# Picking two experts a token on the logits, one scan with restarts, tables made at the start

**Profile.** How to read it: one execution, slowest core, us unless ns; L and a number is a source line. 1 busy time by engine, 2 the same in 40 slices (tenths; PEclk the granted TensorE clock), 3 DMA queues, 4 the chain that set the end, 5 groups by cost and what they waited for, 6 DMA issues and landing times. The chain is left out here.

```text
span 1187.5 us, 33720 instructions
## 1 busy us (share of the span) xinstructions
PE 1004.0 (85%) x10838; PEld 713.3 (60%) x10961; DVE 848.0 (71%) x2718; ACT 698.7 (59%) x1452; POOL 533.5 (45%) x548
## 2 busy tenths in 40 slices
PE   2878988999889999866988943999999999999960
PEld 1445555555555555533555532799999999988850
DVE  5778888888888888898767143855555555798736
ACT  1177777777787777754666442555555556555530
POOL 1134444434444444425788672466643333344422
PEclk9989999999999999987889555999999999999995
DMA  4923332233432233304144241122221111344224
GB/s 108 356 77 95 101 109 73 67 92 101 110 89 70 81 102 101 103 17 113 50 120 121 106 126 41 50 71 71 71 57 49 45 49 47 107 138 121 75 71 124
DMA packets 103327, 109.08 MB, mean 92 GB/s; under 512 B 15441, under 2 KB 84305, under 8 KB 103217
## 3 DMA queue, kind: packets, MB, share of 16 engines
q1 hardware_dynamic: 93616, 88.86, 26.3%
q0 software_dynamic: 8640, 17.97, 4.6%
q10 hardware_dynamic: 960, 0.79, 0.2%
HBM read 58.25 MB, written 44.33 MB: 86 GB/s over the span
## 5 line engine op out<-in xcount | busy, mean ns | idle before, releaser
L849 ACT ACTIVATE probs<-t_bank 128x512 f32<-128x512 f32 x256 | 153.0, 597 | 163.2 <-PE t_bank L706 109.1
L963 DVE TENSOR_REDUCE partial_max<-s_bank 128x4 f32<-128x512 f32 x256 | 176.5, 689 | 99.4 <-PE s_bank L712 97.7
L1345 POOL DMA_INDIRECT y_rows<-y_out,y_row x142 | 138.6, 976 | 195.2 <-ACT y_out L1468 187.7
L629 POOL TENSOR_SCALAR_AFFINE_SELECT probs<-probs 128x1024 f32<-128x1024 f32 x128 | 139.5, 1095 | 181.3 <-ACT probs L849 180.7
L706 PE MATMUL t_bank<-arena 51*128 51x128 bf16 (+2 forms) x1792 | 211.0, 252 | 0.4 <-ACT probs L849 0.2
L768 PE MATMUL c_bank<-probs,v_aug 128*32 128x128 f32 (+2 forms) x3584 | 192.9, 343 | 5.0 <-POOL probs L629 4.9
L971 DVE TENSOR_REDUCE partial_max<-s_bank 128x4 f32<-128x512 f32 x256 | 174.3, 681 | 0.0
L1519 PEld LDWEIGHTS y_bank<-arena,h_t 128*128 128x128 f32 x1136 | 147.4, 191 | 17.8 <-issue 6.4
L1468 ACT ACTIVATE y_out<-y_bank,y_weight 128x128 f32<-128x128 f32 x142 | 52.2, 367 | 173.1 <-PE y_bank L1519 169.5
L852 ACT ACTIVATE probs<-t_bank 128x512 f32<-128x512 f32 x256 | 152.6, 596 | 0.0
L1519 PE MATMUL y_bank<-arena,h_t 128*128 x1136 | 150.6, 275 | 2.3 <-ACT h_t L1474 1.5
(11 more groups left out here) (167 smaller groups left out, 1795.3 us busy)
## 6 DMA issues: line engine op xcount, KB each, us to landing
parts<-part SPq DMA_DIRECT2D x96, 128.0 KB, 2.4
arena<-parts SPq DMA_DIRECT2D x128, 96.0 KB
x_in<-x_slots SPq DMA_DIRECT2D x142, 66.0 KB
x_slots<-probs SPq DMA_DIRECT2D x16, 528.0 KB, 6.1
arena<-parts SPq DMA_DIRECT2D x128, 64.0 KB
picks<-y_rows SPq DMA_DIRECT2D x32, 256.0 KB
x_t<-in_x_t SPq DMA_DIRECT2D x16, 256.0 KB, 2.9
arena<-parts SPq DMA_DIRECT2D x128, 32.0 KB
```

Of the source, the lines that this page charges most:

```text
L629: pool.affine_select(out=blocks, in_=blocks, compare_op=ALU.is_ge, fill=0.0, base=0, pattern=[[0, PAIR * NT], [1, P]], channel_multiplier= ...
L849: act.activation(diagonal, t_bank[0][:], ACT.Exp, scale=SCALE).then_inc(t_taken[0], 1)
L963: nc.vector.tensor_reduce(partial_max[:, half, at, DIAG_CELL::CELLS], s_bank[0][:].rearrange("p (n c) -> p n c", n=NT), AX.X, ALU.max).the ...
L1345: pool.indirect_dma_start(out=y_rows, out_offset=bass.IndirectOffsetOnAxis(ap=y_row[:, t.block(-3):t.block(-3) + 1], axis=0), in_=y_out[t. ...
```

**Starting point.**

- time, median of 3 (lowest to highest): 1181.49 us (1179.75 to 1182.5)
- time of the profiled execution: 1189.56 us
- its span: 1187.5 us
- mean granted TensorE clock: 0.928
- busy TensorE, VectorE, ScalarE, GpSimd: 1004.0, 848.0, 698.7, 533.5 us

**Task.**

```python
logits = x @ gate_w + gate_b                      # [8192, 8]
probs = softmax(logits)
top_w, top_idx = top_k(probs, 2)
top_w = top_w / sum(top_w)
combine = zeros(T, 8); combine[t, top_idx[t]] = top_w[t]
h = silu(einsum('td,edf->tef', x, w1)) * einsum('td,edf->tef', x, w3)
out = einsum('ted,te->td', einsum('tef,efd->ted', h, w2), combine)
x = layernorm(x + out)
```

**Patch.** Both experts are picked on the logits less their maximum instead of on probabilities. The first expert's rank is found where that difference is zero; it is then masked with a large negative number and the second maximum, `below`, is taken. The weights are 1/(1+exp(below)) and exp(below)/(1+exp(below)), so ScalarE takes one exponential a token instead of eight. The eight running sums become one over all experts; the factor table `in_expert`, made by GpSimd at the start, is zero at each expert's first tile and one elsewhere. Four conversions of number tables move from the routing turn to the last slots before the first full turn. Stages are spread over slots and steps anew.

```diff
--- before.py
+++ after.py
@@ -54,7 +54,7 @@
 PERIOD = 6
 FIRST_STEPS = 8
 
-ROUTING_STEPS = {-1: (0,), 0: (1, 2), 1: (3, 4), 2: (5, 6), 3: (7, 8), 4: (9,), 5: (10,), 6: (11, 12), 7: (13, 14)}
+ROUTING_STEPS = {-1: (0, 1), 0: (2, 3), 1: (4,), 2: (5, 6), 3: (7,), 4: (9,), 5: (10,), 6: (11, 12), 7: (13, 14)}
 TILES_STEP, RANKS_STEP = 4, 6
 CG = 4
 
@@ -62,7 +62,7 @@
 ROW_COL, FIRST_COL, WEIGHT_COL = D, D + 1, D + 2
 XC = WEIGHT_COL + TOP_K
 ZERO_COLS = 8 * XC
-ROUTING_SLOTS = {0: (0,), 1: (1, 2), 2: (3, 4), 3: (5, 6), 4: (7, 8), 7: (10,), 10: (12,), 11: (13,), 12: (14,)}
+ROUTING_SLOTS = {0: (0,), 1: (1,), 2: (2, 3), 3: (4,), 4: (5, 6), 7: (10,), 8: (7,), 10: (12,), 11: (13,), 12: (14,)}
 SCATTER_SLOT = 12
 SCATTERS = ((2, 1), (2, 1), (2, 1), (1, 1), (1, 1))
 
@@ -197,9 +197,11 @@
         self.ones_row = sb("ones_row", [P, most])
         self.wide = {n: sb(n, [P, most, E], dt) for n, dt in (("prob", F32), ("match", F32), ("one_hot1", BF16), ("one_hot2", BF16))}
         self.chosen = sb("chosen", [P, most, E], BF16)
-        self.tile_sum = sb("tile_sum", [P, E, most])
-        self.tile_end = sb("tile_end", [P, E, most])
-        self.thin = {n: sb(n, [P, most]) for n in ("top", "total", "inverse", "first_rank", "prob1", "prob2")}
+        self.tile_sum = sb("tile_sum", [P, E * most])
+        self.tile_end = sb("tile_end", [P, E * most])
+
+        self.in_expert = [sb(f"in_expert{c}", [P, E * n]) for c, (_, n) in enumerate(self.chunks)]
+        self.thin = {n: sb(n, [P, most]) for n in ("top", "total", "inverse", "first_rank", "below", "exp_below")}
         self.slot = [sb(f"slot{k}", [P, self.tiles], I32) for k in range(TOP_K)]
         self.few = {n: sb(n, [P, E]) for n in ("filled", "ends", "starts")}
         self.few_i = sb("few_i", [P, E], I32)
@@ -213,8 +215,9 @@
         self.zeroed = sem("zeroed")
         self.made = sem("routing_made")
         self.iota_made = sem("iota_made")
+        self.firsts_made = sem("firsts_made")
         self.linked = sem("linked")
-        self.logits_shifted = sem("logits_shifted")
+        self.second_found = sem("second_found")
         self.exp_done = sem("exp_done")
         self.chosen_made = sem("chosen_made")
         self.slots_made = sem("slots_made")
@@ -263,7 +266,11 @@
         pool.memset(self.earlier[:], 1.0).then_inc(self.made, 1)
         pool.memset(self.ones16[:], 1.0).then_inc(self.made, 1)
         pool.memset(self.ones_row[:], 1.0).then_inc(self.made, 1)
-        pool.wait_ge(self.made, 3)
+        for x in self.in_expert:
+            pool.memset(x[:], 1.0).then_inc(self.made, 1)
+        pool.wait_ge(self.made, 5)
+        for x, (_, n) in zip(self.in_expert, self.chunks):
+            pool.memset(x[:, 0::n], 0.0).then_inc(self.firsts_made, 1)
         pool.affine_select(out=self.earlier[:], in_=self.earlier[:], compare_op=ALU.is_ge, fill=0.0, base=-1,
                            pattern=[[1, P]], channel_multiplier=-1).then_inc(self.made, 1)
 
@@ -283,13 +290,29 @@
 
     def exponentials(self, act, c):
         n = self.chunks[c][1]
-        act.wait_ge(self.logits_shifted, c + 1)
-        act.activation(self.wide["prob"][:, 0:n, :], self.wide["match"][:, 0:n, :], ACT.Exp).then_inc(self.exp_done, 1)
+        act.wait_ge(self.second_found, c + 1)
+        act.activation(self.thin["exp_below"][:, 0:n], self.thin["below"][:, 0:n], ACT.Exp).then_inc(self.exp_done, 1)
+
+    def tables(self, dve):
+
+        v = self.nc.vector
+
+        def link(ins):
+            self.links += 1
+            ins.then_inc(self.linked, 1)
+
+        dve.wait_ge(self.iota_made, 4)
+        dve.wait_ge(self.firsts_made, 2)
+        link(v.tensor_copy(self.x1[:, :, ROW_COL], self.row_i[:]))
+        link(v.tensor_copy(self.spare[:], self.spare_i[:]))
+        link(v.tensor_copy(self.rank[:], self.iota_i[:]))
+        link(v.tensor_copy(self.block_no[:], self.block_i[:]))
+        dve.wait_ge(self.linked, self.links)
 
     def count_tiles(self, pe, c, bank):
 
         n = self.chunks[c][1]
-        pe.wait_ge(self.made, 4)
+        pe.wait_ge(self.made, 6)
         pe.wait_ge(self.chosen_made, c + 1)
         return pe.matmul(bank[:, 0:n * E], self.ones16[:], self.chosen[:, 0:n, :].rearrange("p n e -> p (n e)"), start=True, stop=True)
 
@@ -313,58 +336,46 @@
         t0, n = self.chunks[c]
         nb = self.blocks[c]
         prob, match, one_hot1, one_hot2 = (self.wide[x][:, 0:n, :] for x in ("prob", "match", "one_hot1", "one_hot2"))
-        top, total, inverse, first_rank, prob1, prob2 = (self.thin[x][:, 0:n] for x in (
-            "top", "total", "inverse", "first_rank", "prob1", "prob2"))
+        top, total, inverse, first_rank, below, exp_below = (self.thin[x][:, 0:n] for x in (
+            "top", "total", "inverse", "first_rank", "below", "exp_below"))
         filled, ends, starts = (self.few[x][:] for x in ("filled", "ends", "starts"))
-        sums, ends_t = self.tile_sum[:, :, 0:n], self.tile_end[:, :, 0:n]
+        sums, ends_t = (x[:, 0:E * n].rearrange("p (e n) -> p e n", e=E) for x in (self.tile_sum, self.tile_end))
         per_tile = lambda x: x.rearrange("p (n o) -> p n o", o=1).to_broadcast([P, n, E])
         ranks = self.rank[:].rearrange("p (o e) -> p o e", o=1).to_broadcast([P, n, E])
         here = self.logits[:, t0:t0 + n, :]
 
         if stage == 0:
-            if c == 0:
-                dve.wait_ge(self.iota_made, 4)
-                link(v.tensor_copy(self.x1[:, :, ROW_COL], self.row_i[:]))
-                link(v.tensor_copy(self.spare[:], self.spare_i[:]))
-                link(v.tensor_copy(self.rank[:], self.iota_i[:]))
-                link(v.tensor_copy(self.block_no[:], self.block_i[:]))
             link(v.tensor_reduce(top, here, AX.X, ALU.max))
-            v.tensor_tensor(match, here, per_tile(top), ALU.subtract).then_inc(self.logits_shifted, 1)
+            link(v.tensor_tensor(match, here, per_tile(top), ALU.subtract))
         elif stage == 1:
-            dve.wait_ge(self.exp_done, c + 1)
-            link(v.tensor_reduce(total, prob, AX.X, ALU.add))
-            link(v.reciprocal(inverse, total))
-            link(v.tensor_tensor(prob, prob, per_tile(inverse), ALU.mult))
+            link(v.scalar_tensor_tensor(out=prob, in0=match, scalar=0.0, in1=ranks, op0=ALU.is_equal, op1=ALU.mult))
+            link(v.tensor_reduce(first_rank, prob, AX.X, ALU.max))
         elif stage == 2:
-            link(v.tensor_reduce(prob1, prob, AX.X, ALU.max))
-            link(v.tensor_tensor(match, prob, per_tile(prob1), ALU.is_equal))
-        elif stage == 3:
-            link(v.tensor_tensor(match, match, ranks, ALU.mult))
-            link(v.tensor_reduce(first_rank, match, AX.X, ALU.max))
-        elif stage == 4:
             link(v.tensor_scalar(self.x1[:, t0:t0 + n, FIRST_COL], first_rank, -1.0, float(E), ALU.mult, ALU.add))
             link(v.tensor_tensor(one_hot1, ranks, per_tile(first_rank), ALU.is_equal))
-            link(v.scalar_tensor_tensor(out=prob, in0=one_hot1, scalar=-2.0, in1=prob, op0=ALU.mult, op1=ALU.add))
+        elif stage == 3:
+            link(v.scalar_tensor_tensor(out=match, in0=one_hot1, scalar=MASKED, in1=match, op0=ALU.mult, op1=ALU.add))
+            v.tensor_reduce(below, match, AX.X, ALU.max).then_inc(self.second_found, 1)
+            dve.wait_ge(self.second_found, c + 1)
+        elif stage == 4:
+            link(v.tensor_tensor(prob, match, per_tile(below), ALU.is_equal))
+            link(v.tensor_tensor(prob, prob, ranks, ALU.mult))
         elif stage == 5:
-            link(v.tensor_reduce(prob2, prob, AX.X, ALU.max))
-            link(v.tensor_tensor(match, prob, per_tile(prob2), ALU.is_equal))
+            link(v.tensor_reduce(first_rank, prob, AX.X, ALU.max))
+            link(v.tensor_tensor(one_hot2, ranks, per_tile(first_rank), ALU.is_equal))
         elif stage == 6:
-            link(v.tensor_tensor(match, match, ranks, ALU.mult))
-            link(v.tensor_reduce(first_rank, match, AX.X, ALU.max))
+            v.tensor_tensor(self.chosen[:, 0:n, :], one_hot1, one_hot2, ALU.add).then_inc(self.chosen_made, 1)
         elif stage == 7:
-            link(v.tensor_tensor(one_hot2, ranks, per_tile(first_rank), ALU.is_equal))
-            v.tensor_tensor(self.chosen[:, 0:n, :], one_hot1, one_hot2, ALU.add).then_inc(self.chosen_made, 1)
-        elif stage == 8:
-            link(v.tensor_tensor(total, prob1, prob2, ALU.add))
+
+            dve.wait_ge(self.exp_done, c + 1)
+            link(v.tensor_scalar(total, exp_below, 1.0, None, ALU.add))
             link(v.reciprocal(inverse, total))
-            link(v.tensor_tensor(self.x1[:, t0:t0 + n, WEIGHT_COL + 0], prob1, inverse, ALU.mult))
-            link(v.tensor_tensor(self.x1[:, t0:t0 + n, WEIGHT_COL + 1], prob2, inverse, ALU.mult))
+            link(v.tensor_copy(self.x1[:, t0:t0 + n, WEIGHT_COL + 0], inverse))
+            link(v.tensor_tensor(self.x1[:, t0:t0 + n, WEIGHT_COL + 1], exp_below, inverse, ALU.mult))
         elif stage == 9:
```

(9 more changed lines are left out.)

**After the run.** The edit saved 0.7% of the run time.

| | before | after |
|---|---|---|
| time, median of 6 (lowest to highest) | 1181.51 us (1179.75 to 1182.51) | 1173.93 us (1171.58 to 1178.38) |
| ratio, 95% interval | | 0.993 (0.9909 to 0.9951) |
| time and span of the profiled execution | 1189.56, 1187.5 us | 1171.58, 1169.8 us |
| mean granted TensorE clock in it | 0.928 | 0.939 |

The kernel is 7.6 us faster; the interval of the ratio allows 5.8 to 10.8 us. The two profiled executions lie 17.7 us apart in span, which is more than that: the one of before was slow for its kernel (1189.56 against a median of 1181.51). What the change did is therefore read from stretches with a fixed beginning and end, and not from the two spans.

A forecast was written before the change was run, and what follows sets the result against it. VectorE was taken to set the attention turn with the first eleven batches' routing. About 5.2 us there and about 2 us at the expert stage's start, together 7.3, gave 1174.2 us, range 1168.5 to 1179.

The forecast's parts named there:

- Which engine sets the turn: Routing turn of the first eleven batches: VectorE, busy 9.69 of ten us, sets it; its savings come off nearly whole.
- The size of that term, 5.2 us: Routing turn: about 5.2 us shorter, from operations 2.1, reciprocal 0.43, copies 0.8, scans 1.0 to 1.5, gaps some 0.5.
- The four table copies are free at the start: Four copies, 0.8 us together, move from the routing turn to the program's start, where VectorE waits for TensorE anyway.
- The expert stage, 2 us: Routing of the last five batches: most of TensorE's waits of 0.76, 0.92 and 0.58 us go, about 2 us.
- the exponential's new place costs nothing: Start of the expert stage: exponentials leave the middle of VectorE's chain; no cost on ScalarE was named.
- nothing was counted behind those three waits: Start of the expert stage: ranks and block numbers behind TensorE's waits are not touched; no saving was given there.
- The scan, 0.5 to 1.0 us: Routing turn: eight scans, 2.0 us together, become one of 352 elements at 0.5 to 1.0, saving 1.0 to 1.5.
- The clock: TensorE's granted clock, 0.84 in the routing turn against 1.00 before, can add to the gain or take from it.
- the way to a slower kernel: Turns behind the routing turn: shifted work keeps TensorE longer at the lower clock, about 1188 us; chance of slower 0.04.

**Why the prediction was right, and where its terms were off.**

**The outcome and its cause.** The change made the kernel 7.6 us faster, 1173.93 against 1181.51 us, ratio 0.993 (0.9909 to 0.9951). The main cause is VectorE's work in the one attention turn that carries the routing of the first eleven batches. VectorE sets that turn, and with its busy time 5.4 us smaller (49.53 to 44.12 us) the turn, from the first routing instruction to the end of the block numbers, went from 54.09 to 47.45 us. With the routing of these batches alone put back as it was, and the rest of the change kept, that turn took 54.39 us and the kernel 1178.96 us: 5.0 us of the gain went back. That kernel is still 2.1 us faster than the one before (ratio 0.9974, 0.9953 to 0.9996), and what it keeps of the change is the routing of the last five batches.

**Which engine sets the turn.** The prediction said that VectorE does, and that what it loses there comes off the time nearly whole. That held: VectorE stays busy 44.12 us of the turn's 47.5, and with the old routing put back the turn grew by 6.9 us and the median by 5.0, where a median is known to about 2.5 us. Eight scans instead of one, put back alone, made the turn 1.4 us longer, with VectorE's waits for TensorE as before, 0.42 and 1.20 us.

**The size of that term, 5.2 us.** It was predicted from four wide operations at 0.52 us, one reciprocal, four table copies, the scans and the gaps, which add up to 4.8 to 5.3; the trace gave 6.6. With the gaps behind them these parts come to 4.9 in the traces: the wide operations 2.2, the reciprocal 0.46, the copies 0.90 (503.20 to 504.10), the scans 2.27 to 0.93, so 1.34. Two things were not counted. VectorE was idle 1.9 us in the turn instead of 2.5, mostly in waits for TensorE. And VectorE's operations on two tensors collide with GpSimd's: two of them took 0.92 and 1.29 us in the turn before where they take 0.53 otherwise, one took 0.83 after, net 0.86 us. The last 0.2 us lie in how closely the maxima follow each other. How large both are depends on when the engines happen to meet, and that is luck. With only the last five batches' routing put back, so with the same program in this turn, such an operation took 1.36 us, a wait for TensorE's scores 1.84 instead of 1.20, and the turn 48.53; with only the exponential of the expert stage moved that wait was 1.84 too, the operation 0.81, and the turn 47.98. Taken over the three traces the turn is 5.6 to 6.6 us shorter, and the predicted 5.2 lies just below.

**The four table copies are free at the start.** The prediction expected VectorE to wait for TensorE there. It did: it still waits 5.92 us for TensorE's first scores behind them (6.72 us before), and the logits of the first batch come at 138.2 us (138.3 before).

**The expert stage, 2 us.** The prediction said that the exponentials no longer stand in VectorE's chain and that most of TensorE's waits of 0.76, 0.92 and 0.58 us go, while the ranks and block numbers behind them are not touched. The waits went down to 0.29 and 0.42 us, but the traces gave 1.3 us (30.61 to 29.32 from the barrier to the tenth transpose of a block); with this part alone put back the stretch took 30.66 us, though the median, 1173.71 us against the changed kernel's 1173.93, did not resolve it. Two steps failed, in opposite directions.

The first is that the exponential's new place costs nothing. It moved behind the first silu on ScalarE, and exp and silu need different tables: three table loads of 1.28 us where there had been one, the last of them ahead of the second silu, for which VectorE's gated product then waited 1.61 us. With the exponential moved ahead of the first silu, and nothing else changed, one load was left and the stretch took 28.18 us. The kernel took 1171.87 us, 2.1 less, which the intervals do not resolve. TensorE's clock rose about 2 us earlier in that execution; in the one with the first eleven batches' routing put back the clock rose early too, with the three loads in place, and the stretch took 29.20 us, so 1.0 of the 1.1 us is the loads' doing. The Trainium skill, ScalarE: Activation LUTs, section "What ACT_TABLE_LOAD costs", gives about 1283 ns for such a load, which the trace shows as 1.28 us; the 1380 ns of drain that it adds do not show here, where silu starts 0.01 us behind the load (717.84 plus 1.28, and 719.13).

The second is that nothing was counted behind those three waits. From TensorE's sixth to its eighth transpose, where the one scan stands for eight, it took 6.50 us instead of 7.26, and 7.24 with the eight scans put back: 0.7 us. Up to the sixth transpose, where the three waits lie, the change saved only 0.5 us (16.69 to 16.17), and 1.7 with the exponential ahead of the first silu (15.03). So the predicted 2 us for the waits was near what they were worth without the loads, 1.7 us; the loads took 1.1 of that back, and the scan added 0.7.

**The scan, 0.5 to 1.0 us.** It took 0.89 us for 352 elements, where a reduction of 352 takes 0.51 to 0.52. The Trainium skill, DVE: opcode table, instruction layouts, handler registers and perf-mode slots, section "6. Datapath and trigger behaviour", says that `tensor_tensor_scan` runs at half throughput. The trace agrees: from 8 elements (0.17 us) to 352 (0.89) the scan takes 2.1 ns an element, and a reduction from 160 (0.32 us) to 352 (0.52) 1.0 ns. One long scan wins over eight short ones through their fixed part alone.

**The clock.** The prediction named TensorE's clock as what could add or take, and a lower clock in the turns behind as the way to a slower kernel. The mean granted clock over the routing turn was 0.81 before and 0.89 after, so the turn lost low-clock time rather than adding it. The profiled executions show 9.6 us less between the routing turn and the barrier (173.05 and 163.42 us), but with the old turn put back that stretch took 164.78 us, so this does not come from the change. Its granted clock was 0.70 in the profiled execution before, and 0.76 in the changed kernel's and with the old turn put back. What sets it from one execution to the next was not tried.

The total of 7.3 us met the 7.6 measured, but through one term too small by 0.4 to 1.4 us and one too large by 0.7, which offset each other; so close a match is luck, the more so as the measured gain is itself known to about 2.5 us.

**What to carry to other kernels.**

Look for the turn that differs from its neighbours, and ask there which engine is without gaps: a few short operations on that engine, which are nothing in the totals, come off the end nearly whole. Before moving an activation to another place in ScalarE's order, look at which table stands loaded before and behind it; a function that is called once belongs next to where its table is loaded already. And when the median moves by a few microseconds, measure fixed stretches in the traces: the spans of the two profiled executions here differed by 17.7 us, more than twice what the change is worth. Such a stretch too moved by up to 1.1 us between three traces with the same program in it.

**What the runs showed of the hardware that was not expected.**

VectorE's operations on two tensors in the on-chip memory (SBUF) waited for GpSimd's running one. The operation at 513.08 us before took 1.29 us instead of 0.53 and ended 0.37 us behind the end of a causal mask (512.80 to 514.00); the one at 505.99 after took 0.83 and ended 0.38 us behind an addition (505.17 to 506.44); with the old routing of the last five batches put back, the same operation took 1.36 with an addition from 506.51 to 507.78, again 0.38 behind its end. VectorE's reductions, with one input, took their usual 0.51 to 0.52 us beside the same GpSimd operations. GpSimd's timeline before:

```profile
...
507.96 1.59 POOL L643 TENSOR_TENSOR res<-res,o_bias 128x512 f32<-128x512 f32 x1
512.80 1.20 POOL L629 TENSOR_SCALAR_AFFINE_SELECT probs<-probs 128x1024 f32<-128x1024 f32 x1 [3.25 <-ACT probs L849]
...
534.20 2.12 POOL L541 TENSOR_TENSOR part<-arena,part 128x1024 bf16<-128x1024 f32 x1 [8.04 <-ACT part L877]
...
```

The Trainium skill, SBUF — State Buffer, section "Who interferes with whom", has this as a lock on a port pair that VectorE's two-input operations need and its reductions do not; the trace agrees on both. VectorE's negation of 32 elements written as bf16, one input, took 1.93 us beside GpSimd's subtraction in both kernels, where it takes 0.18 elsewhere; it too ended with it.
